# GpSimd's layer normalisation: a semaphore in place of a drain between the power and the scaling

### Which function is being tuned?

```python
def _layernorm(x, axis=-1, eps=1e-05):
    m = jnp.mean(x, axis=axis, keepdims=True)
    v = jnp.var(x, axis=axis, keepdims=True)
    return (x - m) / jnp.sqrt(v + eps)
...
    x = _layernorm(x + _L0_gnn_ref(x, nodemask, adj, ...), axis=-1)   # gated relational conv
    x = _layernorm(x + _L1_gnn_ref(x, adj, ...), axis=-1)             # one-head attention, elu
    x = _layernorm(x + _L2_gnn_ref(x, adj, ...), axis=-1)             # 8-head attention
    x = _layernorm(x + _L3_gnn_ref(x, adj, ...), axis=-1)             # 8-head additive attention
    return x
```

### Which lines change?

The power raises a semaphore `rstd` when it has finished, and GpSimd waits for that semaphore's count before the scaling. The drain between the two is gone. The count grows by one for each batch and layer, in program order.

```diff
             pool.wait_ge(sem(f"L{L}_stats_done"), b + 1)
-            nc.gpsimd.tensor_tensor(ln[s][:, 2 * G:3 * G], ln[s][:, G:2 * G], neghalf[:], ALU.pow)
-            pool.drain()
+            nc.gpsimd.tensor_tensor(ln[s][:, 2 * G:3 * G], ln[s][:, G:2 * G], neghalf[:], ALU.pow)\
+              .then_inc(sem("rstd"), 1)
+            pool.wait_ge(sem("rstd"), BATCHES * L + b + 1)
```

### What does the profiler show before the change?

One profiled execution on the slowest core, in us unless ns is written; L12 is line 12 of the kernel. 1 busy time (PEld: TensorE's weight loads), 2 busy tenths in 40 slices (PEclk: granted clock), 3 DMA queues, 4 the chain that ended last, 5 costly groups with the idle time before them and its releaser, 6 DMA issues.

```text
span 718.7 us, 17483 instructions
## 1 busy us (share of the span) xinstructions
PE 653.0 (91%) x6378; PEld 489.9 (68%) x6378; DVE 600.8 (84%) x1515; ACT 539.4 (75%) x852; POOL 512.9 (71%) x541
## 2 busy tenths in 40 slices
PE   3999799998799999999999998799999999999972
PEld 2888577776456666666666666676777777777751
DVE  4799679998778888988898886798888888888872
ACT  1555589987478777787777776588899899899882
POOL 6477559999675677767777765467776777767785
PEclk9999999999589999999999999999999999999996
DMA  9900000000000000000000000000100000100001
GB/s 255 279 3 1 2 0 1 2 1 2 0 1 2 3 1 2 1 2 1 2 2 2 2 1 2 1 2 1 31 16 16 16 17 16 31 16 16 16 16 44
DMA packets 28897, 14.91 MB, mean 21 GB/s; under 512 B 1926, under 2 KB 28812, under 8 KB 28812
## 3 DMA queue, kind: packets, MB, share of 16 engines
q1 hardware_dynamic: 25344, 12.59, 6.8%
q10 hardware_dynamic: 3468, 1.20, 0.8%
HBM read 9.59 MB, written 4.19 MB: 19 GB/s over the span
## 4 chain that ended last, share of the span: by engine, by line
PE 50%; DVE 18%; POOL 15%; issue 8%; POOLq 4%; ACT 4%; DMA 1%; DVEq 0%; ACTq 0%
PE pair L1083 15%; POOL arena L666 7%; PE pair L1269 5%; POOLq L527 4%; PE quad L1218 4%; DVE arena L993 3%; DVE nmx L999 3%; POOL yb L673 3%; POOL X L532 2%; PE quad L1136 2%; PE pair L1234 2%; PE pair L1248 2%; PE pair L1240 2%; POOL ln L526 2%; PE pair L1205 2%
## 5 line engine op out<-in xcount | busy, mean ns | idle before, releaser
L666 POOL TENSOR_TENSOR arena<-arena,nmx 128x1024 f32<-128x1024 f32 x64 | 121.3, 1896 | 74.0 <-DVE nmx L999 73.8
L644 POOL TENSOR_TENSOR arena<-arena,nmx 128x1024 f32<-128x1024 f32 x64 | 121.3, 1895 | 68.2 <-DVE nmx L1021 68.2
L1083 PE MATMUL pair<-identf,arena 128*128 128x128 f32 x1088 | 151.9, 282 | 0.9 <-DVE yb L1045 0.9
L1083 PEld LDWEIGHTS pair<-identf,arena 128*128 128x128 f32 x1088 | 118.1, 142 | 32.0 <-issue 31.0
L532 POOL TENSOR_SCALAR X<-yb,ln 128x128 f32<-128x128 f32 x256 | 113.7, 456 | 8.6 <-issue 8.6
L526 POOL TENSOR_TENSOR ln<-ln,neghalf 128x4 f32<-128x4 f32 x64 | 66.7, 1043 | 32.8 <-DVE ln L566 32.7
L792 ACT ACTIVATE arena<-quad 128x1024 f32<-128x1024 f32 x64 | 66.2, 1034 | 25.4 <-PE quad L1172 25.3
L1012 DVE TENSOR_TENSOR arena<-quad,mask 128x1024 f32<-128x1024 f32 x64 | 77.7, 1214 | 3.5 <-PE quad L1218 2.9
L1021 DVE TENSOR_REDUCE nmx<-arena 128x8 f32<-128x1024 f32 x64 | 78.0, 1218 | 1.8
L999 DVE TENSOR_REDUCE nmx<-arena 128x8 f32<-128x1024 f32 x64 | 78.0, 1218 | 1.7
L993 DVE TENSOR_TENSOR arena<-quad,arena 128x1024 f32<-128x1024 f32 x64 | 77.6, 1213 | 2.0 <-ACT arena L792 1.8
(11 more groups left out here) (190 smaller groups left out, 1431.9 us busy)
## 6 DMA issues: line engine op xcount, KB each, us to landing
X<-in_x SPq DMA_DIRECT2D x16, 256.0 KB, 5.5
arena<-in_adj SPq DMA_DIRECT2D x16, 256.0 KB, 5.6
out<-X SPq DMA_DIRECT2D x16, 256.0 KB, 2.3
nat_all<-in_L_gnn_W ACTq DMA_DIRECT2D x2, 64.0 KB, 5.3
w<-in_L_gnn_W ACTq DMA_DIRECT2D x2, 64.0 KB, 5.9
nat_all<-in_L_gnn_W_loop ACTq DMA_DIRECT2D x1, 64.0 KB, 2.7
nat_all<-in_L_gnn_Wg_loop ACTq DMA_DIRECT2D x1, 64.0 KB, 3.4
nat_all<-in_L_gnn_a ACTq DMA_DIRECT2D x1, 64.0 KB, 5.1
```

What stands on the lines that cost most here:

```text
L644: nc.gpsimd.tensor_tensor(v3(P2[t % 3], HEADS), v3(P2[t % 3], HEADS), nmx2[t % 2][:].unsqueeze(2).broadcast_to([128, HEADS, N]), ALU.add)\
L666: nc.gpsimd.tensor_tensor(v3(p, HEADS), v3(p, HEADS), nmx2[(t - 1) % 2][:].unsqueeze(2).broadcast_to([128, HEADS, N]), ALU.add)\
L1083: last = nc.tensor.transpose(dst[:, cols(i)], src[:, cols(i)], identf[:])
```

### How long did it take before?

| what | value |
|---|---|
| median of 3 runs | 723.36 us |
| profiled execution, time | 720.54 us |
| profiled execution, span | 718.7 us |
| TensorE busy | 653.0 us (91%) |
| VectorE busy | 600.8 us (84%) |
| ScalarE busy | 539.4 us (75%) |
| GpSimd busy | 512.9 us (71%) |
| the power (L526), 64 times | 66.7 us, 1043 ns each |
| the scaling (L532), 256 times | 113.7 us, 456 ns each |
| mean granted clock of TensorE | 0.975 |

### What did the forecast say?

The prediction took GpSimd to be part of the pacing loop only in the last layer; of 64 x 0.11 = 7.0 us only 16 x 0.11 = 1.8 us count, 723.4 to 721.6 us, 8 times in 10 between 720.4 and 723.3.

### What happened to the run time?

Run time stayed within half a per cent, down by 0.36%.

The changed kernel takes 720.94 us (median of 6 executions, 719.82 to 722.20) beside 723.44 us before. The ratio is 0.9964, with a 95% interval of 0.9951 to 0.9978: 2.5 us, or 0.36%, less. The profiled execution of the changed kernel took 722.20 us, with a span of 720.3 us; it was the longest of the six, so the two pages can't be compared by their totals.

The account below looks back on a forecast made before the run.

Parts of the forecast that it names:

- Which layer pays: Power-to-scaling handoffs: only the last layer's 16 of 64 count; in layers 0 to 2 shorter handoffs only lengthen GpSimd's waits.
- That GpSimd is in the loop of the last layer: Last layer: GpSimd works without a stop from VectorE's row maximum to the residual sum, for which VectorE waits, 15.7 us.
- The size of a handoff: Between power and scaling: the gap falls from 0.18 us to the semaphore's 0.07 us, saving 0.11 us each.
- the last layer's term: Last layer's 16 batches: 16 x 0.11 = 1.8 us saved.
- The way to a slower kernel: Power to scaling: semaphore returns later than the drain, 16 x 0.06 = 1.0 us added, 724.4 us; chance of slower 0.05.

### Why was the prediction right, and where its terms were off?

The main cause: in the last layer the stretch from GpSimd's power to its scaling lies in the loop that sets the pace, and the semaphore cut it by 0.072 us in each of 16 batches, 1.15 us in all. A further 0.5 to 0.7 us came at the end of the kernel, where more of TensorE's work was done before its clock fell. Together that is 1.7 to 1.9 us. In three pairs of profiled executions, one with the drain in the last layer and one with the semaphore there, the stretch from the start of that layer to the end of the kernel differs by 1.2, 1.6 and 1.9 us, and the means of 35 executions of the one kernel and 12 of the other on one chip differ by 2.0 us. The rest of the measured 2.5 us has no row of its own; the clocks that the few executions of the first comparison got can carry it, which wasn't shown.

- **Which layer pays: right.** The prediction counted the last layer's 16 handoffs and none of the 48 others. With the semaphore in the last layer alone the kernel took 721.58 us beside 723.02 before, ratio 0.9979 (0.9963 to 0.9995). With it in the first three layers alone it took 722.90, ratio 1.0002 (0.9984 to 1.0019), although the gap shrank there too: the waits took it up, as the prediction had it, for instance GpSimd's wait ahead of the power in layer 0, 0.65 us after 0.58. Two things stay open. With the semaphore in the last layer alone the kernel gained only 0.9 to 1.1 us at nearly equal clock, against 1.7 to 2.0 us for the whole change. And a memset of 0.31 us behind the power in the first three layers alone made the kernel about 2 us longer, 0.4 us of it in the last batch of layer 1 and where layer 2 passes into the last layer, so a stretch of that length isn't wholly free there.
- **That GpSimd is in the loop of the last layer: right.** The prediction followed the loop from VectorE's row maximum through GpSimd's subtraction, power, scaling, second subtraction and sum back to VectorE. A memset of 0.31 us put between power and scaling in that layer stretched the gap by 0.26 us and the period of a batch by 0.25 us, to 15.68, and the time by about 3.5 us. The same memset in the first three layers left their periods as they were.
- **The size of a handoff: 0.11 us said, 0.072 us measured.** This step was mis-sized. The prediction took the semaphore's gap from two small selects in the setup, 0.07 us. Between the power and the scaling it is 0.104 us, against 0.176 with the drain. So the last layer's term was 1.15 us and not 1.8. The Trainium skill, in "GPSIMD Engine Reference", section "Instruction dispatch", says that an instruction's completion gates whatever waits on its semaphore but doesn't hold back the next GpSimd instruction. The trace agrees: an operation with no wait ahead of it starts 0.05 us before the one ahead has ended (the power at 515.16, behind a subtraction from 513.31 that takes 1.90), and with the wait the scaling starts 0.10 us after.
- **What the prediction left out: the end.** It let the gain of each batch add up and stop there. The kernel with the semaphore in the last layer alone reached the last stretch 1.39 us earlier than the one with the drain there, 0.38 us of it from before the layer. TensorE's clock fell from 2.4 to 1.2 GHz at nearly the same time in both, and so the one did 16 matmuls in 0.64 us that took the other 1.08. From the last but one sum to the end it gained 0.86 us, of which two handoffs are 0.14; between the kernel before and the changed kernel it was 0.66 and 0.68 us. How much the end gives depends on where the clock happens to fall: with the memset in the first three layers alone it fell earlier after that sum, and the same last stretch took 17.6 and not 17.1 to 17.2 us. This omission and the too-large handoff nearly cancelled, so that 721.6 us came near to 720.94 was in part luck.
- **The way to a slower kernel, a gap of 0.24 us a handoff as before the first select of the setup: it did not occur.** The gap was 0.104 us in layers 0, 2 and 3 alike.

### What carries over to other kernels?

In this kernel a drain between two dependent operations of one engine cost measurable time only where that engine is in the loop that sets the pace; one can read this from whether the next engine waits for its result in every turn, and prove it by lengthening the same place in one stage at a time. Multiply by the turns of that stage alone. Where the difference sought is some tenths of a per cent, compare many executions, with their granted clocks beside them, and periods of one stage, not spans of two profiled executions: here the faster kernel's profiled span was the longer one.

### What did the runs show of the hardware that was not expected?

- GpSimd's handoff through a semaphore depends on what follows: 0.104 us to the scaling, 0.06 us to a memset. The drain took 0.176 us to the scaling.
- Executions of one program on one core of one chip ran from 720.60 to 724.95 us, with mean granted clocks of 0.970 to 0.980. The mean clock doesn't order the times fully: 4 executions at 0.973 average 724.50 us and 8 at 0.970 average 724.05. The shorter stretches at 1.2 GHz come at places that differ between profiled executions: 6.8 us long where layer 1 starts in the two of the changed kernel, and absent there in the two of the kernel before.
